# ViT tower on one core: query and key projections in three blocks of 128 columns, contraction 128+64, fronts two images ahead

### What does this kernel compute?

```python
h = _L0_tok_ref(x, ...)                        # (16, 256, 192)
n = _layernorm(h)
qkv = (n @ W_attn + b_attn).reshape(b, s, 3, 12, 16)
q, k, v = (qkv[:, :, 0], qkv[:, :, 1], qkv[:, :, 2])
scores = jnp.einsum('bqhd,bkhd->bhqk', q, k) / 4
scores = jnp.where(causal, scores, -jnp.inf)
out = jnp.einsum('bhqk,bkhd->bqhd', jax.nn.softmax(scores), v).reshape(b, s, 192)
h = h + out @ W_proj + b_proj
h = h + _L0_ffn_ref(_layernorm(h), ...)        # tree walk over 21 nodes
```

### What does the change do?

Queries and keys together have 384 columns; they become three blocks of 128 (done in two rounds: blocks 0 and 1, then block 2), with the columns regrouped so that each block holds 64 rows of queries and 64 of keys. The contraction of 192 is 128 rows and a rest of 64. The rest of queries and keys uses rows 64 to 127 of the array, and the rest of the values and of the output projection rows 0 to 63; the two kinds of rest are issued alternately. The front of an image is computed two steps before its own instead of one, with two sets of `PART`, three of `QS` and `KS` and four of `VA`. The normalisation and the copy of the values go from VectorE to ScalarE; the bias of the values is folded into the bias of the projection, which GpSimd adds to HT. All max transposes share one bank (number 5). The order of every engine in a step is new; the prologue is regrouped and holds the fronts of images 0 and 1, and the first step takes the last tokens.

```diff
--- before
+++ after
+BLOCKS = 2 * D // P
+VRING, RING = 4, 3
+REST = D - P
+ROUNDS = (slice(0, 2), slice(2, 3))
...
-        XNT = sb("XNT", [HALF, 2, S])
-        PART = [sb(f"PART{i}", [HALF, 4, S], bf16) for i in range(PARTS)]
-        RES = sb("RES", [HALF, 4, S])
-        QS = [sb(f"QS{i}", [KM, H, S], bf16) for i in range(2)]
-        KS = [sb(f"KS{i}", [KM, H, S], bf16) for i in range(2)]
-        VA = [sb(f"VA{i}", [P, TT, H, 32]) for i in range(2)]
+        XNT = sb("XNT", [P, 2, S])
+        PART = [sb(f"PART{i}", [P, BLOCKS, S], bf16) for i in range(2 * PARTS)]
+        RES = sb("RES", [P, BLOCKS, S])
+        QS = [sb(f"QS{i}", [KM, H, S], bf16) for i in range(RING)]
+        KS = [sb(f"KS{i}", [KM, H, S], bf16) for i in range(RING)]
+        VA = [sb(f"VA{i}", [P, TT, H, 32]) for i in range(VRING)]
...
+        def parts(b):
+            return PART[PARTS * (b.off % 2):PARTS * (b.off % 2 + 1)]
+        def keys_bank(b):
+            return BANK[O_BANK[1] if b.off < 2 else MB]
...
+            def stack(f, w, n):
+                sp.wait_ge((p0_ok, p1_ok, p2_ok)[n], f.count(2, 2))
+                dst = (QS, KS)[w][f.off % RING]
+                for k in TERMS[w][n]:
+                    sp.dma_start(dst[HS * k:HS * (k + 1), :, :].rearrange("r h s -> r (h s)"),
+                                 parts(f)[n][EMB * w:EMB * (w + 1), :, :].rearrange("p m s -> p (m s)")).then_inc(stacked[w][f.off % 2], 16)
+            def maxima(b, g):
+                sp.wait_ge(mt_ok, b.count(G, g + 1))
+                sp.dma_start(QS[b.off % RING][KQ:KM, HG * g:HG * (g + 1), :], MT[:, g, :]).then_inc(m_in[g], 16)
...
+            for n in range(B):
+                b, f = Image(0, n), Image(0, n + 1)
+                if n + 1 < B:
+                    if n > 1:
+                        sp.wait_ge(st_ps, SU * (n - 1))
+                    stack(f, 0, 0)
+                    stack(f, 1, 0)
+                maxima(b, 0)
+                if n + 1 < B:
+                    stack(f, 0, 1)
+                    stack(f, 1, 1)
+                maxima(b, 1)
+                if n + 1 < B:
+                    stack(f, 0, 2)
+                    stack(f, 1, 2)
+                maxima(b, 2)
...
+            def biased(b):
+                pool.wait_ge(xn_ok, b.count(1, 1))
+                if b.first:
+                    pool.wait_ge(bpv_ok, 1)
+                hv = HT[:, TT * b.off:TT * (b.off + 1), :]
+                pool.tensor_tensor(hv, hv, BPV[:, :].rearrange("p (a d) -> p a d", a=1).broadcast_to([P, TT, D]), ALU.add).then_inc(hb_ok, 1)
...
+            def norm(b):
+                act.wait_ge(nmr_ok, 2 if b.off < 4 else 3)
+                act.wait_ge(xt_ps, b.count(1))
+                for t in range(TT):
+                    k = TT * b.off + t
+                    ins = nc.scalar.activation(XN[:, t, :], HT[:, k, :], ACT.Identity, bias=NMR[:, k:k + 1], scale=RSTD[:, k:k + 1])
+                ins.then_inc(xn_ok, 1)
+            def values(b):
+                act.wait_ge(v_ps, b.count(1, 1))
+                if b.first:
+                    act.wait_ge(va_init, 2 * VRING)
+                if b.off >= VRING:
+                    act.wait_ge(av_ps, (b - VRING + 1).count(3))
+                nc.scalar.copy(VA[b.off % VRING][:, :, :, 0:HS], BANK[MA][:, 0:2 * D].rearrange("p (t h d) -> p t h d", t=TT, h=H)).then_inc(v_ok, 1)
...
-            def step(b, par, has_ahead, has_front, has_back, has_old):
+                nc.scalar.copy(MT[:, g, :], BANK[O_BANK[1]][0:2 * HG, 0:S // 2].bitcast(bf16)).then_inc(mt_ok, 1)
+            def step(b, par):
+                f = b + 2
+                has_front, has_ahead = f.off < B, f.off + 1 < B
+                if has_ahead:
+                    norm(f + 1)
                 if has_front:
-                    first_part(b + 1, 0)
-                if has_back:
-                    exp(b - 1, 1 - par, 6)
-                    exp(b - 1, 1 - par, 7)
-                    out_group(b - 1, False)
+                    values(f)
+                    first_part(f, 0)
+                maxima(b, 0)
+                exp(b - 1, 1 - par, 6)
+                exp(b - 1, 1 - par, 7)
+                exp(b - 1, 1 - par, 8)
+                out_group(b - 1, False)
                 if has_front:
-                    middle(b + 1, 0)
-                if has_back:
-                    exp(b - 1, 1 - par, 8)
-                maxima(b, 0)
-                if b.first:
-                    deviations(2, OTHERS)
+                    middle(f, 0)
+                maxima(b, 1)
                 if has_front:
-                    first_part(b + 1, 1)
-                if has_front:
-                    middle(b + 1, 1)
-                if has_back:
-                    out_group(b - 1, True)
+                    first_part(f, 1)
                 exp(b, par, 0)
                 exp(b, par, 1)
-                maxima(b, 1)
+                out_group(b - 1, True)
                 exp(b, par, 2)
-                if has_back:
-                    outputs_t(b - 1)
+                if has_front:
+                    middle(f, 1)
+                exp(b, par, 3)
                 if has_ahead:
-                    front(b + 2)
-                exp(b, par, 3)
+                    front(f + 1)
+                outputs_t(b - 1)
                 maxima(b, 2)
                 exp(b, par, 4)
                 exp(b, par, 5)
...
+            def rest(b, w):
+                dve.wait_ge(p0_ok, b.count(2, w + 1))
+                if b.second:
+                    dve.wait_ge(p2_ok, 2)
+                elif not b.first:
+                    dve.wait_ge(p2_ok, (b - 1).count(2, w + 1))
+                bank = keys_bank(b) if w else BANK[MB]
+                for m in range(2 - w):
+                    ins = nc.vector.scalar_tensor_tensor(RES[:, 2 * w + m, :], bank[:, m * S:(m + 1) * S],
+                                                         BQK[:, 2 * w + m:2 * w + m + 1], parts(b)[0][:, 2 * w + m, :], ALU.add, ALU.subtract)
+                ins.then_inc(r_ok, 1)
...
+            def residual(b):
+                dve.wait_ge(pj_ps, b.count(1, 1))
+                dve.wait_ge(hb_ok, b.count(1, 1))
+                hv = HT[:, TT * b.off:TT * (b.off + 1), :]
+                nc.vector.tensor_tensor(hv, BANK[MA][:, 0:2 * D].rearrange("p (t d) -> p t d", t=2), hv, ALU.add).then_inc(h2_ok, 1)
+            def residual_statistics(b):
+                dve.wait_ge(h2_ok, b.count(1, 1))
+                for t in range(TT):
+                    nc.vector.bn_stats(ST2[:, t, :], HT[:, TT * b.off + t, :]).then_inc(st2_ok, 1)
+                dve.wait_ge(st2_ok, b.count(2, 2))
+                for t in range(TT):
+                    nc.vector.bn_aggr(MV[:, TT * b.off + t, :], ST2[:, t, :]).then_inc(mv2_ok, 1)
+            def step(b, par):
+                f = b + 2
+                has_front, has_old = f.off < B, b.off >= 2
+                row_max(b, par, 0)
+                row_max(b, par, 1)
+                row_max(b, par, 2)
+                minus_max(b, 0)
+                row_max(b, par, 3)
+                row_max(b, par, 4)
+                if has_front:
+                    rest(f, 0)
+                row_max(b, par, 5)
+                minus_max(b, 1)
+                if has_old:
+                    residual(b - 2)
+                row_max(b, par, 6)
+                if has_front:
+                    rest(f, 1)
+                row_max(b, par, 7)
+                row_max(b, par, 8)
+                normalise(b - 1, 1)
+                normalise(b - 1, 0)
+                minus_max(b, 2)
+                if has_old:
+                    residual_statistics(b - 2)
...
             def xn_t(b):
                 pe.wait_ge(xn_ok, b.count(1, 1))
-                if b.first:
+                if b.off < 2:
                     pe.wait_ge(dve_d, 12)
-                elif b.second:
-                    pe.wait_ge(r_ok, 2)
                 else:
-                    pe.wait_ge(v_ok, (b - 1).count(1, 1))
-                bank = BANK[MA if b.second else MB]
+                    pe.wait_ge(r_ok, b.count(2))
+                bank = BANK[O_BANK[0] if b.second else MB]
                 for k in range(2):
                     for t in range(TT):
-                        ins = nc.tensor.transpose(bank[0:HALF, k * S + t * P:k * S + (t + 1) * P], XN[:, t, k * HALF:(k + 1) * HALF], ID[:, :])
+                        ins = nc.tensor.transpose(bank[:, k * S + t * P:k * S + (t + 1) * P], XN[:, t, k * REST:k * REST + P], ID[:, :])
                 ins.then_inc(xt_ps, 1)
...
-            def qk(b, w):
+            def qk_wait(b, w):
                 pe.wait_ge(xnt_ok, b.count(1, 1))
-                if b.second and w == 0:
-                    pe.wait_ge(v_ok, 1)
-                if w == 0 and not (b.first or b.second):
-                    pe.wait_ge(mt_ok, (b - 2).count(G, G))
-                if w == 1 and b.first:
-                    pe.wait_ge(dve_d, 12 - 1)
```

(205 more changed lines are left out.)

484 lines of the change are left out of this document (244 added, 240 removed).

### What does the profiler show before the change?

One profiled execution on the slowest core, in us unless ns is written; L12 is line 12 of the kernel. 1 busy time (PEld: TensorE's weight loads), 2 busy tenths in 40 slices (PEclk: granted clock), 3 DMA queues, 4 the chain that ended last, 5 costly groups with the idle time before them and its releaser, 6 DMA issues.

```text
span 446.5 us, 8660 instructions
## 1 busy us (share of the span) xinstructions
PE 369.4 (83%) x3065; PEld 273.8 (61%) x3096; DVE 291.2 (65%) x750; ACT 222.4 (50%) x440; POOL 156.5 (35%) x325
## 2 busy tenths in 40 slices
PE   2831598978788999999999999999998999768754
PEld 2811295667355776766767667766676676547633
DVE  2100112448756588888878788888798877797576
ACT  1310023335255656566556465565564665584653
POOL 5777100001134343344344333533443435236110
PEclk9965589989659999999999999999999999998867
DMA  8411002006212131231221312312203123000008
GB/s 229 112 20 20 8 8 57 1 0 109 62 46 63 48 108 46 63 99 37 83 72 38 106 47 64 92 45 82 81 29 109 51 59 99 11 1 2 1 1 282
DMA packets 33737, 27.83 MB, mean 62 GB/s; under 512 B 7198, under 2 KB 33244, under 8 KB 33696
## 3 DMA queue, kind: packets, MB, share of 16 engines
q1 hardware_dynamic: 30240, 24.70, 19.3%
q0 software_dynamic: 1184, 1.58, 1.6%
q10 hardware_dynamic: 2272, 1.01, 1.1%
HBM read 4.85 MB, written 3.15 MB: 18 GB/s over the span
## 4 chain that ended last, share of the span: by engine, by line
PE 54%; DVE 14%; issue 9%; SPq 7%; DMA 7%; ACT 6%; another core or an unknown queue 1%; POOL 0%; DVEq 0%; ACTq 0%
SPq L264 7%; PE bank L955 7%; DMA QS<-MT 6%; PE bank L1086 6%; PE bank L1097 5%; PE bank L1118 4%; PE bank L1175 3%; PE bank L1156 3%; PE bank L1160 3%; PE bank L1191 3%; DVE MX L697 2%; PE bank L1207 2%; PE bank L1139 2%; PE bank L1113 2%; PE bank L1056 2%
## 5 line engine op out<-in xcount | busy, mean ns | idle before, releaser
L475 ACT ACTIVATE PT<-bank 128x512 f32<-128x512 f32 x144 | 82.3, 594 | 17.9 <-PE bank L1156 14.1
L319 POOL TENSOR_TENSOR PART<-RES,PART 96x512 bf16<-96x512 f32 x31 | 35.7, 1153 | 111.7 <-ACT PART L455 109.7
L697 DVE TENSOR_REDUCE MX<-bank 128x2 f32<-128x512 f32 x96 | 64.4, 684 | 9.2 <-PE bank L1119 7.1
L334 POOL TENSOR_SCALAR_AFFINE_SELECT PT<-PT 128x256 f32<-128x256 f32 x144 | 66.4, 474 | 0.0
L1086 PE MATMUL bank<-XNT,WA 96*96 96x256 f32 x256 | 63.9, 394 | 0.7 <-issue 0.6
L330 POOL TENSOR_TENSOR CARRY<-CARRY 1x1 f32<-1x1 f32 x96 | 17.9, 186 | 129.7 <-ACT PT L475 129.7
L695 DVE TENSOR_REDUCE MX<-bank 128x4 f32<-128x512 f32 x48 | 33.0, 687 | 30.6 <-PE bank L1114 15.6
L955 PE MATMUL bank<-X,OH 128*128 128x192 f32 x128 | 29.7, 380 | 24.7 <-issue 16.3
L1086 PEld LDWEIGHTS bank<-XNT,WA 96*96 96x96 f32 x256 | 40.9, 169 | 12.3 <-issue 1.4
L955 PEld LDWEIGHTS bank<-X,OH 128*128 128x128 f32 x128 | 25.7, 226 | 27.4 <-issue 19.0
L1118 PE MATMUL bank<-KS,QS 96*128 96x256 bf16 x192 | 38.2, 281 | 3.1 <-DVE MX L695 2.0
(11 more groups left out here) (138 smaller groups left out, 677.1 us busy)
## 6 DMA issues: line engine op xcount, KB each, us to landing
QS<-PART SPq DMA_DIRECT2D x96, 96.0 KB, 2.9
KS<-PART SPq DMA_DIRECT2D x93, 96.0 KB, 3.0
out<-HT SPq DMA_DIRECT2D x8, 384.0 KB, 2.7
X<-x SPq DMA_DIRECT2D x8, 96.0 KB
QS<-MT SPq DMA_DIRECT2D x48, 4.0 KB
G<-x,I POOLq DMA_INDIRECT x34
IR<-ix1r SPq DMA_DIRECT2D x1, 512.0 KB
WA<-wa SPq DMA_DIRECT2D x1, 432.0 KB
```

Source lines behind the costliest of these rows:

```text
L319: pool.tensor_tensor(PART[2][:, 2 * w:2 * w + 2, :], RES[:, 2 * w:2 * w + 2, :], PART[1][:, 2 * w:2 * w + 2, :], ALU.subtract).then_inc(p2 ...
L334: pool.affine_select(out=e, in_=e, compare_op=ALU.is_ge, fill=0.0, base=0, pattern=[[0, n], [1, P]], channel_multiplier=-1).then_inc(cut_o ...
L475: nc.scalar.activation(PT[:, v, :], BANK[T_BANK[(SU * par + v) % 2]][:, :], ACT.Exp, scale=SCALE).then_inc(exp_ok, 1)
L697: nc.vector.reduce_max(MX[:, 1, HG * g + 2 * r - 2:HG * g + 2 * r], bank[:, :].rearrange("p (h k) -> p h k", h=2), AX.X).then_inc(max_ok, 1)
```

### How long did it take before?

| | |
|---|---|
| median time | 443.57 us |
| profiled execution, its own time | 448.6 us |
| its span | 446.5 us |
| PE busy | 369.4 us, 83% |
| DVE busy | 291.2 us, 65% |
| ACT busy | 222.4 us, 50% |
| POOL busy | 156.5 us, 35% |
| mean granted clock | 0.914 |

### What was predicted before the run?

The prediction took TensorE to bound the kernel. From 443.6 us it took off 30 for products and 8 for idle time and added 6 for the prologue and last steps: 412 us, range 400 to 428.

### Faster or slower?

The changed kernel took 408.17 us (median of 10 runs) against 446.03 us for the kernel before in runs beside it. The profiled execution took 409.0 us, its span was 407.2 us.

The account below looks back on a forecast made before the run.

Parts of the forecast that it names:

- TensorE bounds the kernel where the change acts: Attention loop: TensorE is busy 46.8 of 50 us at the full granted clock, VectorE 41.1 and ScalarE 28.7.
- 0.88 us per image is safe, since eight products of queries and keys become six: Queries and keys on TensorE: at 0.44 us per product, 3.52 us becomes 2.64 us an image; 14 us over sixteen images.
- The rests run at once and three of them vanish, 1.02 us: 64-row rests in opposite array halves overlap: two value rests and one projection rest vanish, 0.34 us each per image.
- Half of the idle time goes, 8 us: TensorE's idle time in the loop: fronts two images ahead remove 0.5 of 1.2 us an image, 8 us in all.
- 6 us given back by the prologue and the last steps: Both ends of the kernel: a prologue with two fronts and last steps without a front to fill waits cost 6 us.
- The path to the other side: Loop: rests do not overlap and TensorE waits 1 us more per image, taking back 14 us; about 445 us.
- product term: Queries, keys, values and projection on TensorE: fewer products and overlapping rests save likely 1.9 us an image, 30 us in all.

### Why was the prediction right, and where its terms were off?

The prediction was 412 us from 443.6, and 408.2 us were measured, beside 446.0 for the kernel before: the direction and the range were right. The main cause, as the traces show it: TensorE set the pace before and after, and an image in the middle of the loop takes 14.93 us instead of 17.86 (14.87 and 17.73 on average over images 1 to 13). Of the 2.93 us, 1.52 are products of queries, keys, values and projection (6.27 to 4.75 us, by starts in the two traces). The other 1.41 are mostly waits of TensorE: 1.04 us that the record counts as idle (1.16 to 0.12 us an image) and 0.37 us that it hides in busy time; three waits of the kernel before make 1.29 of the 1.41 by starts. Images 1 to 13 make 37.1 of the 39.3 us between the two profiled spans.

**"TensorE bounds the kernel where the change acts": right.** It was busy 46.8 of 50 us before and 49.6 after, at the full granted clock. When the same products were made dearer by issuing the rests of the contraction (192 rows are 128 and a rest of 64) apart from each other, the period grew by 1.75 us.

**"0.88 us per image is safe, since eight products of queries and keys become six": right in size at one height, but not safe.** It priced a 128-row and a 64-row product at the 0.44 us of a 96-row one and put nothing for going from one height to the other. With every rest run over the full 128 rows, on zero weights, and nothing side by side, four products took 1.73 us, 0.43 each, and all products of an image 5.45 instead of 6.27: 0.82 us gained, and 413.4 us in all. With the same products in the same order but the rests at 64 rows the kernel took 428.5 us. The 15 us between them are the eight changes of height of an image, 1.09 us together. In the kernel before with only the three blocks put in, where the height alternates with every product, four products took 2.47 us, 0.62 each, so six cost 3.7 us where eight had cost 3.52.

**"The rests run at once and three of them vanish, 1.02 us": right in kind, too large.** The rests start 0.01 us apart in the trace. Four rests of queries and values took 1.06 us instead of the sum of 1.56, and three of keys and projection 0.85 instead of 1.12: 0.77 us of overlap. Against the form with full-height rests the products of an image take 0.70 us less and the period is 0.66 us shorter, since entering the 64-row group costs time too. Both terms together were put at 1.9 us an image and measured 1.52: 24 us over 16 images and not 30. The Trainium skill, TensorEngine Tiling (Array Packing), section Key Properties, states both halves, that different tiles run in parallel and that a change of the tiling mode drains TensorE; the trace agrees with both, by the starts at 222.52 and 222.53 us and by the 0.14 us that each change of height cost.

**"Half of the idle time goes, 8 us": too small.** Nearly all of it went, 1.04 of 1.16 us an image, about 14 us over 13 images. In the kernel before TensorE waited for a ScalarE copy out of a bank that the max transposes shared, for VectorE's maxima and for the transfer of a max transpose, and by starts these three cost 1.29 us an image. Moving vector work and the new order did this together. With normalisation and value copy back on VectorE the changed kernel took 415.9 us and its period 15.68 us, TensorE waiting longer for VectorE's maxima. The same move made alone in the kernel before brought only 4 us (441.0 us), and its wait for the maxima stayed (9.6 us in 150, before 9.8). The new period also needs the stacking transfers early, which the fronts two images ahead allow: with these transfers started late in the step, the first scores waited up to 3.4 us for them and the kernel took 466.4 us. How the waits divide between lead, order and bank sharing was not separated.

**"6 us given back by the prologue and the last steps": right in part, wrong in sum.** The prologue did not lengthen: the first row maximum came 3.5 us earlier. Image 0 took 1.8 us less, but at a granted clock of 0.82 against 0.55 before, so that this says little of the order. Only the end lost, 3.7 us from image 15's first maximum on; the mean granted clock there was 0.80 against 0.85 before. In the changed kernel TensorE was busy 2.50 of 5 us at 350 to 355 us, and the granted clock was 0.67 and 0.50 in the next two stretches. Its rows by stretch (busy us of PE, PEld, DVE, ACT and POOL, then granted clock, DMA share, GB/s):

```profile
350.00:355.00 5.00, 2.50 (x33) 1.55 (x31) 2.31 (x12) 3.48 (x6) 1.99 (x6) 1.00 0.00 1
355.00:360.00 5.00, 3.80 (x34) 3.07 (x33) 4.45 (x12) 4.02 (x8) 2.19 (x7) 0.67 0.00 0
360.00:365.00 5.00, 5.00 (x41) 3.22 (x40) 2.93 (x10) 1.26 (x4) 2.76 (x6) 0.50 0.00 0
```

0.50 is the 1.2 GHz level. In the form with full-height rests the same end took 62.2 us instead of 66.6, at a mean granted clock of 0.87.

So the sum came out near in part by luck: a product term 6 us too large stood against idle time and edges that were some 13 us too pessimistic (39.3 us between the spans less 24 for the products, where the forecast had 2).

**The path to the other side, rests that do not overlap and a worse order, about 445 us: not taken.** With the rests issued apart in the new order the kernel took 428.5 us, so the missing overlap alone would not have led there. A worse order can cost that much and more: the three blocks in the old order, with fronts one image ahead, took 497.2 us, by dearer products and, for the larger part, by scores that wait behind SyncE's queue of stacking transfers. So the blocks paid in an order in which transfers start early and heights change seldom; which parts of the order are needed was tested only as told above.

### What carries over to other kernels?

Price a product by the row of its own height, and count the changes between heights in TensorE's program: a shorter contraction saved nothing by itself, and a rest should either be grouped with rests in the other half of the array or be padded with zero weights to the full height. Try the padded form first: it is simple and came within 5 us of the other. Before regrouping columns, ask which transfers could start after the first half of a projection and no longer can: here the change that works computes its fronts two images ahead. A unit relieved of work gave 4 us while another order of waits held the bounding engine, and 8 us once that order was right. Measure waits from start to start: of the 0.75 us an image that VectorE's work cost, the idle column showed 0.2.

### What did the runs show of the hardware?

Each change between 128-row and 64-row fp32 products kept the weight loads away for 0.33 us where the products had 256 columns and for 0.23 us at 192, and cost some 0.14 us of TensorE's time when the rests were grouped by two; four products cost 2.47 us alternating and 1.73 us at one height. Products of 96 and 128 rows mixed without such a gap. Rests of 64 rows in the two halves of the array, into different banks, started 0.01 us apart. And a kernel that waits pays twice: with the late transfers TensorE was granted 0.93 of its clock in the loop instead of 1.00, and its two 128-row products of queries took 1.71 us from start to start instead of 0.86 in one of the images.
